# Block quantization in a transformer layer: five of six calls on GpSimd instead of every other one, the square on ScalarE, and smaller scratch

### What does this kernel compute?

```python
def _quantize_elem(x, ebits, mfrac, max_norm):
    ax = jnp.abs(x)
    priv = jnp.floor(jnp.log2(jnp.where(ax == 0, 1.0, ax)))
    min_exp = float(-2 ** (ebits - 1) + 2)
    priv = jnp.maximum(priv, min_exp)
    scale = jnp.exp2(priv - mfrac)
    q = jnp.round(x / scale) * scale
    return jnp.clip(q, -max_norm, max_norm)

def _quantize_mx(x, ebits, mfrac, emax_elem, max_norm):
    ...
    amax = jnp.max(jnp.abs(xb), axis=-1, keepdims=True)
    sexp = jnp.floor(jnp.log2(jnp.where(amax == 0, 1.0, amax))) - emax_elem
    sexp = jnp.clip(sexp, -SCALE_EMAX, SCALE_EMAX)
    scale = jnp.exp2(sexp)
    q = _quantize_elem(xb / scale, ebits, mfrac, max_norm) * scale
    return q.reshape(shp)

gate = _mx_linear(x, w_gate)          # x 2048 wide, 8192 outputs
up = _mx_linear(x, w_up)
inter = jax.nn.silu(gate) * up
return _mx_linear(inter, w_down)      # then x + this, and a layer norm
```

### What was edited?

A pattern of six decides the engine of a call: the first of six goes to VectorE, the other five to GpSimd. The square moves to ScalarE for all calls. md becomes two tiles per engine, used in turn. The ta tile of the feed-forward stage is gone: weight calls use part of INTER, intermediate calls part of WST, each with that tile's keys. WQN shrinks to one half tile. The four middle operations stay on VectorE; y stays one tile per engine.

```diff
+        QPAT = (0, 1, 1, 1, 1, 1)
...
-            se = "gp" if (k % 2 == 1) else "dve"
-            y, md, ta = tmp["y"][se], tmp["md"][se], tmp["ta"]
+            se = "gp" if QPAT[k % len(QPAT)] else "dve"
+            par = tmp["p" + se]
+            tmp["p" + se] = 1 - par
+            y, md = tmp["y"][se], tmp["md"][se][par]
+            ta, ta_keys = tasp
             ky = tmp["ky"] + se
-            kta = tmp["ky"] + "ta"
+            kmd = ky + "d" + str(par)
...
             p.ts(yv, yv, hi, -hi, Alu.min, Alu.max, [ky], [ky], eng=se)
-            p.tt(mdv, yv, yv, Alu.mult, [ky], [ky + "d"], eng=se)
+            p.act(mdv, yv, Act.Square, [ky], [kmd])
             p.ts(tav, mdv, 4.0, smalls[:, kc_col:kc_col + 1], Alu.is_ge, Alu.mult,
-                 [ky + "d", "sm_KC"], [kta])
+                 [kmd, "sm_KC"], list(ta_keys))
...
-            p.tt(mdv, mdv, tav, Alu.add, [ky + "d", kta], [ky + "d"])
+            p.tt(mdv, mdv, tav, Alu.add, [kmd] + list(ta_keys), [kmd])
...
-            WQN = sf("WQN", [128, H], BF16)
+            WQN = sf("WQN", [128, H // 2], BF16)
...
-                        md={"dve": sf("fmd0", [128, HW2])[:], "gp": sf("fmd1", [128, HW2])[:]},
-                        ta=sf("fta0", [128, HW2])[:],
-                        ky="wc")
+                        md={"dve": [sf("fmd0", [128, HW2])[:], sf("fmd1", [128, HW2])[:]],
+                            "gp": [sf("fmd2", [128, HW2])[:], sf("fmd3", [128, HW2])[:]]},
+                        ky="wc", pdve=0, pgp=0)
...
-                        wq_sl = WQN[:, hh * 1024:(hh + 1) * 1024]
+                        wq_sl = WQN[:]
                         emit_quant(wst[:, hh * 1024:(hh + 1) * 1024], [kst], ib, scw[:], c0,
-                                   ["scw", "invw"], wq_sl, [f"wqn{hh}"],
-                                   7, CLAMP_W, tmpw, mgF)
+                                   ["scw", "invw"], wq_sl, ["wqn"],
+                                   7, CLAMP_W, tmpw, (INTER[:, 0:1024],
+                                                      ["int_0", "int_1"]))
...
-                              dst, wq_sl, reads=[f"wqn{hh}"], writes=[wkey], transpose=True)
+                              dst, wq_sl, reads=["wqn"], writes=[wkey], transpose=True)
...
-                                   ["intq"], 6, CLAMP_A, tmpi, mgF)
+                                   ["intq"], 6, CLAMP_A, tmpi,
+                                   (WST[:, 0:1024], ["wst0"]))
```

More of the change, by code:

```diff
@@ L224, in build_program @@
         QC = [0]
+        QPAT = (0, 1, 1, 1, 1, 1)
         def emit_quant(src_ap, src_keys, inv_bc, scale_tile_ap, blk0, scale_keys,
-                       out_ap, out_keys, kc_col, hi, tmp, mg):
+                       out_ap, out_keys, kc_col, hi, tmp, tasp):
             k = QC[0]
             QC[0] += 1
-            se = "gp" if (k % 2 == 1) else "dve"
-            y, md, ta = tmp["y"][se], tmp["md"][se], tmp["ta"]
+            se = "gp" if QPAT[k % len(QPAT)] else "dve"
[3 more added lines that the diff above has]
+            ta, ta_keys = tasp
             ky = tmp["ky"] + se
-            kta = tmp["ky"] + "ta"
+            kmd = ky + "d" + str(par)
             W = src_ap.shape[-1] if len(src_ap.shape) == 2 else None
@@ L239, in emit_quant @@
             p.ts(yv, yv, hi, -hi, Alu.min, Alu.max, [ky], [ky], eng=se)
-            p.tt(mdv, yv, yv, Alu.mult, [ky], [ky + "d"], eng=se)
+            p.act(mdv, yv, Act.Square, [ky], [kmd])
             p.ts(tav, mdv, 4.0, smalls[:, kc_col:kc_col + 1], Alu.is_ge, Alu.mult,
-                 [ky + "d", "sm_KC"], [kta])
+                 [kmd, "sm_KC"], list(ta_keys))
             p.ts(mdv, mdv, 16.0, smalls[:, kc_col + 2:kc_col + 3], Alu.is_ge, Alu.mult,
-                 [ky + "d", "sm_KC"], [ky + "d"])
-            p.tt(mdv, mdv, tav, Alu.add, [ky + "d", kta], [ky + "d"])
+                 [kmd, "sm_KC"], [kmd])
+            p.tt(mdv, mdv, tav, Alu.add, [kmd] + list(ta_keys), [kmd])
             p.ts(mdv, mdv, smalls[:, kc_col:kc_col + 1], None, Alu.add, None,
-                 [ky + "d", "sm_KC"], [ky + "d"])
-            p.tt(yv, yv, mdv, Alu.add, [ky, ky + "d"], [ky], eng=se)
-            p.tt(yv, yv, mdv, Alu.subtract, [ky, ky + "d"], [ky], eng=se)
+                 [kmd, "sm_KC"], [kmd])
+            p.tt(yv, yv, mdv, Alu.add, [ky, kmd], [ky], eng=se)
+            p.tt(yv, yv, mdv, Alu.subtract, [ky, kmd], [ky], eng=se)
             scb = scale_tile_ap[:, blk0: blk0 + W // 32].unsqueeze(2).broadcast_to(
@@ L462, in build_program @@
             tmpq = dict(y={"dve": sc_("qy0", [128, H])[:], "gp": sc_("qy1", [128, H])[:]},
[L463 to L466, removed]
+                        md={"dve": [sc_("qmd0", [128, H])[:], sc_("qmd1", [128, H])[:]],
+                            "gp": [sc_("qmd2", [128, H])[:], sc_("qmd3", [128, H])[:]]},
+                        ky="qc", pdve=0, pgp=0)
+            qta = sc_("qta0", [128, H])[:]
             for tt in range(NTT):
@@ L477, in build_program @@
                 emit_quant(tile, [f"big2_{tt}"], ib, sc_x[:], tt * 64, ["inv_x", "sc_x"],
-                           XQ[:, tt * H:(tt + 1) * H], [f"xq_{tt}"], 6, CLAMP_A, tmpq, mgC)
+                           XQ[:, tt * H:(tt + 1) * H], [f"xq_{tt}"], 6, CLAMP_A, tmpq,
+                           (qta, ["qcta"]))
                 p.dma("sp", "d_xq",
@@ L511, in build_program @@
             psU = pf("psU", [128, 512])
-            mgF = None
             psYl = [pf(f"psY{i_}", [128, 512]) for i_ in range(4)]
```

### What did one profiled run look like?

One profiled execution on the slowest core, in us unless ns is written; L12 is line 12 of the kernel. 1 busy time (PEld: TensorE's weight loads), 2 busy tenths in 40 slices (PEclk: granted clock), 3 DMA queues, 4 the chain that ended last, 5 costly groups with the idle time before them and its releaser, 6 DMA issues.

```text
span 9147.4 us, 38760 instructions; the slowest of 8 cores (9131.0 to 9147.4 us)
## 1 busy us (share of the span) xinstructions
PE 1720.8 (19%) x6816; PEld 720.0 (8%) x6816; DVE 6623.9 (72%) x8550; ACT 120.5 (1%) x178; POOL 3182.6 (35%) x1388
## 2 busy tenths in 40 slices
PE   4300212112021212111121211202121210212121
PEld 2100101000010101000010100101010000001010
DVE  3498686877868686776868687786868677686867
ACT  0000000000000000000000000000000000000000
POOL 0044333333423243343333233342424334333323
PEclk7555656556565656556565655656565655656565
DMA  3001111111111110111111111111101111111111
GB/s 93 0 16 54 31 46 27 43 34 40 45 35 48 26 47 23 45 40 42 41 31 46 28 43 34 40 45 35 47 26 43 29 45 40 42 42 31 43 31 56
DMA packets 650919, 355.08 MB, mean 39 GB/s; under 512 B 496049, under 2 KB 627506, under 8 KB 633138
## 3 DMA queue, kind: packets, MB, share of 16 engines
q10 hardware_dynamic: 150528, 201.34, 6.8%
q1 hardware_dynamic: 496818, 134.49, 6.5%
q0 software_dynamic: 3328, 16.78, 0.6%
HBM read 222.50 MB, written 8.39 MB: 25 GB/s over the span
## 4 chain that ended last, share of the span: by engine, by line
DVE 62%; PE 14%; issue 11%; POOL 9%; DMA 2%; DVEq 2%; ACT 1%; POOLq 0%; SPq 0%; ACTq 0%
DVE fmd L121 12%; DVE fy L121 9%; DVE fta L126 7%; POOL fy L121 6%; DVE fy L126 5%; DVE fmd L126 5%; PE psY L147 5%; DVE fmd L125 5%; PE psU L147 4%; PE psG L147 3%; DVE s_c L121 2%; DVE s_c L126 2%; DVE PSC L138 2%; POOL WQN L121 2%; DVE s_c L125 2%
## 5 line engine op out<-in xcount | busy, mean ns | idle before, releaser
L121 POOL TENSOR_TENSOR fy<-fy,fmd 128x1024 f32<-128x1024 f32 x448 | 1148.8, 2564 | 2088.2 <-DVE fmd L125 2055.5
L147 PE MATMUL psU<-WUT,XQF 128*128 128x512 bf16 x2048 | 854.1, 417 | 2442.9 <-DMA WUT<-WQN 1866.4
L147 PE MATMUL psG<-WGT,XQF 128*128 128x512 bf16 x2048 | 851.5, 416 | 2377.0 <-DMA WGT<-WQN 1887.8
L121 POOL TENSOR_TENSOR fy<-WST,invw 128x1024 f32<-128x1024 f32 x192 | 484.5, 2523 | 1476.1 <-DVE invw L135 1462.1
L147 PE MATMUL psY<-WDT,INTQF 128*128 128x512 bf16 x2048 | 478.6, 399 | 2315.4 <-DMA WDT<-WQN 2315.4
L126 DVE TENSOR_SCALAR fta<-fmd,smalls 128x1024 f32<-128x1024 f32 x448 | 612.8, 1368 | 200.5 <-POOL fmd L121 175.8
L121 DVE TENSOR_TENSOR INTER<-INTER,psU 128x512 f32<-128x512 f32 x128 | 87.7, 685 | 849.8 <-ACT INTER L143 849.8
L121 DVE TENSOR_TENSOR fmd<-fmd,fta 128x1024 f32<-128x1024 f32 x448 | 610.4, 1362 | 48.5 <-DVE fmd L126 2.3
L121 POOL TENSOR_TENSOR fy<-INTER,invi 128x1024 f32<-128x1024 f32 x32 | 61.1, 1910 | 1634.3 <-DVE invi L135 1634.3
L121 POOL TENSOR_TENSOR fmd<-fy 128x1024 f32<-128x1024 f32 x224 | 573.8, 2562 | 33.8 <-POOL fy L126 0.9
L121 DVE TENSOR_TENSOR fy<-fy,fmd 128x1024 f32<-128x1024 f32 x448 | 549.0, 1225 | 47.0 <-DVE fmd L125 0.5
(11 more groups left out here) (152 smaller groups left out, 2721.6 us busy)
## 6 DMA issues: line engine op xcount, KB each, us to landing
WST<-wg ACTq DMA_DIRECT2D x64, 1024.0 KB, 4.8
WST<-wu ACTq DMA_DIRECT2D x64, 1024.0 KB, 4.8
WST<-wd ACTq DMA_DIRECT2D x64, 1024.0 KB, 6.3
xps<-xP POOLq DMA_DIRECT2D x8, 1024.0 KB, 6.9
BIG<-xT SPq DMA_DIRECT2D x16, 512.0 KB, 19.0
y<-BIG POOLq DMA_DIRECT2D x8, 1024.0 KB, 4.2
WGT<-WQN SPq DMA_TRANSPOSE x128, 2.8
WUT<-WQN SPq DMA_TRANSPOSE x128, 2.8
```

Of the source, the lines that this page charges most:

```text
L121: return self.emit(eng, lambda h: h.tensor_tensor(out, a, b, op), reads, writes)
L147: return self.emit("pe", lambda h: h.matmul(out, lhsT, rhs, start=start, stop=stop), reads, writes, quiet=quiet)
```

### How fast was the old version?

| | |
|---|---|
| time, median of 3 | 9150.3 us (9149.28 to 9154.38) |
| profiled execution | 9148.94 us, span of the slowest core 9147.4 us |
| VectorE (DVE) busy | 6623.9 us, 72% |
| GpSimd (POOL) busy | 3182.6 us, 35% |
| TensorE (PE) busy | 1720.8 us, 19% |
| ScalarE (ACT) busy | 120.5 us, 1% |
| chain that ended last | DVE 62%, PE 14%, issue 11%, POOL 9% |

### What did the forecast say?

Serial GpSimd chains in the 96 weight-tile pairs were taken to bound the kernel. Pairs +520, late wd load +95, other loads +45 and intermediate -40 sum to +620 us: 9770 us, range 9480 to 10000.

### Faster or slower?

The edit cost 7.2% of the run time.

The changed kernel takes 9806.1 us (median; 9801.3 to 9814.8) against 9149.6 us of before in the same comparison: ratio 1.0718, 95% interval 1.0706 to 1.0729, so 656 us longer. The profiled execution spans 9813.2 us, 666 us more than that of before.

The account below looks back on a forecast made before the run.

Parts of the forecast that it names:

- the pair of weight tiles: Weight quantization, four calls per pair: mean 55.0 us per pair, +5.4 us over before, times 96 is +520 us.
- the other loads: Loads other than the late one of wd queue on ScalarE behind the squares: perhaps +45 us in all.
- the intermediate: Quantizations of the feed-forward intermediate free VectorE earlier: about -40 us.
- the late load of down: Load of wd starts behind the last intermediate quantization, which borrows its buffer; some 6 us shows 16 times, +95 us.
- The chain: Each GpSimd weight quantization runs serially through GpSimd, ScalarE, VectorE, GpSimd with one y tile: 15.4 us, from 16.15.
- The other side: GpSimd runs ahead during VectorE's operations: 9.7 us per quantization, pair 32 us, kernel about 7500 us; faster: 0.07.

### Why was the prediction right, and which terms were off?

The forecast was 9770 us, +620 us; measured were 9806 us, +656 us. The main cause of the measured outcome is the share of five calls in six for GpSimd, where each call is a serial chain. With alternating calls put back alone, the rest of the change kept, the kernel took 8688 us, 1118 us less. With the share kept and only the chain broken it took 9003.5 us: 803 of these 1118 us.

The mechanism was right. That the sum came within some 40 us was in part luck: the pair of weight tiles was forecast 111 us too low, and the other loads (40 us), the intermediate (30) and the late load of down (7) were forecast too high; 11 us ahead of the first weights had no term.

**The chain.** The prediction made a GpSimd call 15.4 us long, since GpSimd has one y tile and works in program order: its own front (scaling and clamp), ScalarE's square, four VectorE operations, its own back (add, subtract, scaling). The trace has 15.39 us from call to call, with 5.27 us of GpSimd waiting. The agreement to the last digit is chance: 15.4 comes out with a square of 0.95 us, and with the 1.05 us that the prediction names the sum is 15.5; the square took 1.06 us, and the call 15.24 us from its first start to its last end. That the waiting, and not GpSimd's rate, is most of the cost was shown by giving GpSimd a second y tile and putting the next call's front ahead of this call's back: the same share and operations, 9003.5 us instead of 9806. The strict order is what a page says as well: the Trainium skill, "PSUM — Partial Sum Buffer", section "Engine vs sequencer instructions", calls the queues of ScalarE, VectorE and GpSimd strict FIFO. The trace fits it, but does not test it on GpSimd: the next call's scaling writes the same y tile, so GpSimd would have to wait in any order.

**The pair, +520 us forecast, +631 measured.** This is the term that was mis-sized. Pairs with four calls on GpSimd were forecast at 61.6 us and took 61.8. Pairs with one call on VectorE were forecast at 46.2 us plus a delay of 7 us (call first) or 4 us (call third); they took 54.4 and 52.1 us, so the delays are 8.2 and 5.9 us. The waits behind VectorE's call were forecast well; what had no term is that GpSimd's own operations take longer while VectorE works on its call. In a pair with the call first, GpSimd waits 12.07 us for its four operations instead of 5.27, 6.8 us more, and its scaling and clamp take 2.89 and 1.29 us instead of 1.91 and 1.04, 1.2 us more:

```profile
4193.25 1.23 DVE L121 TENSOR_TENSOR fy<-WST,invw 128x1024 f32<-128x1024 f32 x1
4193.35 2.89 POOL L121 TENSOR_TENSOR fy<-WST,invw 128x1024 f32<-128x1024 f32 x1 [9.20 <-DVE invw L135]
...
4196.40 1.29 POOL L126 TENSOR_SCALAR fy<-fy 128x1024 f32<-128x1024 f32 x1 [0.16 <-POOL fy L121]
...
4204.61 1.23 DVE L121 TENSOR_TENSOR WQN<-fy,scw 128x1024 bf16<-128x1024 f32 x1
4205.75 0.75 DVE L126 TENSOR_SCALAR INTER<-fmd,smalls 128x1024 f32<-128x1024 f32 x1
...
4209.76 4.82 POOL L121 TENSOR_TENSOR fy<-fy,fmd 128x1024 f32<-128x1024 f32 x2 [12.07 <-DVE fmd L125]
```

(VectorE and GpSimd in the timeline of the changed kernel.) In a pair with the call third the last GpSimd call waits 8.53 us, 3.3 us more than 5.27, and GpSimd's operations beside VectorE's call take 2.4 us more, of which the add and subtract alone 1.05 (5.87 instead of 4.82) and the clamp 0.8 (1.82 instead of 1.04):

```profile
3090.55 5.87 POOL L121 TENSOR_TENSOR fy<-fy,fmd 128x1024 f32<-128x1024 f32 x2 [5.27 <-DVE fmd L125]
...
3101.22 1.82 POOL L126 TENSOR_SCALAR fy<-fy 128x1024 f32<-128x1024 f32 x1 [0.16 <-POOL fy L121]
...
3111.57 4.83 POOL L121 TENSOR_TENSOR fy<-fy,fmd 128x1024 f32<-128x1024 f32 x2 [8.53 <-DVE fmd L125]
```

So the waits and the longer operations make 8.0 and 5.7 us of the two delays. The mean over all pairs is 56.15 us against 49.58 before; 6.57 times 96 is 631 us.

**The late load of down, +95 us forecast, +88 measured.** The prediction had the first load of wd (the weights of down) in a slab start behind the last intermediate quantization, since that borrows the load's buffer, and its 6 us show 16 times. That was right in mechanism and size: VectorE's reduction waits 6.67 us for the load where it did not wait before. With a ta tile of its own for the intermediate and the load issued behind the last Silu, the changed kernel took 9701 us, 105 us less; the stretch from a slab's last invi to the end of the next scale search went from 29.7 to 23.3 us, against 24.2 before.

**The other loads behind the squares, +45 us forecast, near 0 measured.** The stretches of weights grew by 636 us, of which the pairs themselves are 631. The loads do come later, but land while GpSimd finishes its last call, for which VectorE waits in any case; only the second pair of down shows some 0.4 us of it per slab.

**The intermediate, -40 us forecast, -70 measured.** The prediction's reason was that VectorE is free for the next tile sooner when a call's ends are on GpSimd. The gain per slab was 4.4 us and not 2.5. With the pattern alone in the kernel before it was 2.7 us, so the forecast fits the pattern; with alternating calls and the rest of the change it was 1.4 us, for which the prediction had nothing.

**The other side.** The prediction's strongest way to a faster kernel was that GpSimd runs ahead during VectorE's operations, a pair takes 32 us and the kernel 7500 us. GpSimd does not run ahead with one y tile. Even with a second y tile and the order changed to let it, a pair took 47.8 us and not 32. In part that is because the two engines' operations slow down beside each other: 11.0 us from call to call where 9.7 was the prediction's figure.

What the other parts of the change are worth depends on the pattern: with alternating calls they save 460 us (9148 to 8688), with five in six 347 us (10153 with the pattern alone, 9806 with the whole change). Where VectorE sets the pace, taking squares off it shortens the pace itself (a pair 49.6 to 44.6 us); where the GpSimd chain does, the square's move only shortens the chain from 16.28 to 15.39 us. Which of these parts gives the 460 us was not separated; the square is the only one that removes VectorE work.

### What carries over to other kernels?

An engine at 72% that hands work to one at 35% looks like balance, but the busy shares do not say what a call costs on the other engine: count the chain from call to call, with every handoff and wait, and compare it with the pace to be beaten (15.4 us for five calls in six against 12.4 us per call before). If the chain is what limits, a second buffer and the next call's front ahead of this one's back can bring much of it back: 803 us here. But ask first whether the work should move at all: going back to alternating calls brought 1118 us. Price the engines' operations as they run beside each other, not alone. A scratch tile borrowed from a load buffer holds that load back until the tile is read, and so can compute put in front of a load's issue on the same engine: look at what waits for the load first.

### What did the runs show of the hardware?

Overlap between VectorE and GpSimd was dearer than I had thought. With a second y tile for GpSimd and the next front ahead, a VectorE operation with a scalar on 128x1024 took 0.75 us while GpSimd was idle and mostly 1.7 to 2.6 us wholly beside it, and the add of two tiles 1.23 us alone and 2.7 to 3.2 us. GpSimd's scaling went from 1.91 to between 2.17 and 2.89 us. In the changed kernel the two mostly take turns, so these operations were short and the pair still long; where they overlapped, a call of GpSimd took 11.0 us and not 9.7.

Not every operation slowed. VectorE's scaling of a weight half, which in a pair with the call first starts 0.1 us ahead of GpSimd's (4193.25 and 4193.35 above), took 1.22 to 1.23 us in every call of the changed kernel, and there it was GpSimd's that took 2.89 us. VectorE's reduction of a weight tile took 2.29 us both alone and beside GpSimd.

The Trainium skill, "GPSIMD Engine Reference", section 8, "Key points", says that GpSimd shares its SBUF interfaces with VectorE, with contention for VectorE's two-port modes or two SBUF inputs. The trace agrees for two SBUF inputs: the add of two tiles slowed, the reduction, which has one input, did not. The operation with a scalar reads one tile as well and slowed; whether it ran in a two-port mode, no run here shows.

ScalarE's square of 128x1024 took 1.06 us and, alternating with Silu, added no table load: five ACT_TABLE_LOAD in the trace before and five after.
